# A conditioned four-layer block on eight cores: other landings, gathers before matrices, lag powers on the modulation, one broadcast load, new instruction orders

### What is the reference?

```python
x = x + einsum('bnh,boh->bno', x, W[id7]) + b[id7]                # L0: a 512x512 matrix per batch
h = relu(x @ w1[id8] + b1[id8])                                   # L1: an adapter per batch
y = x + h @ w2[id8] + b2[id8]
x = x + layernorm(y) * gamma[id8] + beta[id8]
ctx   = causal_ema(x, tau_ctx)                                    # L2
wg    = sigmoid(concat([x, ctx]) @ Wg.T + bg);  gated = x * wg
mod   = 0.5 + sigmoid(gelu(x @ Wn1.T + bn1) @ Wn2.T + bn2)        # (b, t, 32)
traces[d] = causal_ema(gated * mod[..., d], tau_raws[d])
temporal  = sum_d traces[d] * softmax(blend, 0)[d]
gate = sigmoid(temporal @ Wtemp.T + btemp)
soma = gelu(x @ Wsoma.T + bsoma)
x = x + layernorm((soma * gate) @ Wout.T) * gamma + beta
x = x + zX * lap_x(x) + zY * lap_y(x) + zR * x * (1 - x)          # L3, reflecting borders
```

### What does the change do?

Landings: the raw halves of Wg lie where prod and the second W0 landing are, batch 2's W0 lies where acc will be (so its gather waits for nothing), and batch 3's W0 uses the first landing again. Loads: x comes in the order 0, 1, 3, 2; the ctx half of Wg waits for the second half of batch 1's W0; then Wn1, Wsoma, the x half of Wg, Wtemp, the last LN vectors, Wout. The last gamma and beta come by one broadcast load and not by the vector gather and two spreads. The power of the decay for lag j is multiplied into the modulation (`ms`, one part per lag) and not into the blend (`vj`, eight copies); so one product covers all lags of a tile. All five lists of calls are in a new order.

```diff
-        vj = sb("vj", [P, Q, C], f32r)
+        blend_r = sb("blend_r", [P, C], f32r)
-        ms = sb("ms", [P, 2, T], f32r)
-        msh = sb("msh", [P, W2], f32r)
+        ms = sb("ms", [P, sum(TILE_COLS)], f32r)
-        W0_AT = 2 * [w0_land[:, 0], w0_land[:, 1]]
+        W0_AT = [w0_land[:, 0], w0_land[:, 1], work[:, plan["acc"][0]:plan["acc"][0] + CC * C], w0_land[:, 0]]
-        MATRICES = [(wg[C:2 * C], wg_r[:, :, CC:2 * CC], 1.0, R0), (wg[0:C], wg_r[:, :, 0:CC], 1.0, R1),
+        MATRICES = [(wg[C:2 * C], wg_r[:, :, CC:2 * CC], 1.0, R1), (wg[0:C], wg_r[:, :, 0:CC], 1.0, R3),
                     (wsoma, wsoma_r, 1.0, R0), (wtemp, wtemp_r, 1.0, R2), (wout, wout_r, 0.5, R3)]
 # load_matrix
                 if n == WG_CTX:
-                    sp.wait_ge(S["w0_loaded_0_0"], 16)
-                if n == SOMA:
-                    sp.wait_ge(lo_made[WG_CTX], CC)
-                if n >= TEMP:
-                    sp.wait_ge(S["l0_done"], 2 * (n - TEMP + 3))
+                    sp.wait_ge(S["w0_loaded_1_1"], 16)
+                elif n == OUT:
+                    sp.wait_ge(lo_made[WG_X], CC)
+                else:
+                    sp.wait_ge(S["l0_done"], {WG_X: 4, SOMA: 6, TEMP: 8}[n])
+            def load_out_vectors():
+                rows = vec_rows[vec_rows.shape[0] - VECS:vec_rows.shape[0] - VECS + 2].rearrange("(o r) c -> o (r c)", o=1)
+                sp.dma_start(gamma_beta_t[:, :], rows.to_broadcast([P, 2 * C])).then_inc(S["out_vectors_loaded"], 16)
 # SyncE's list
             load_ids()
+            load_x(0)
             load_x(1)
+            load_x(3)
             load_x(2)
-            load_x(0)
-            load_matrix(WG_X)
             load_matrix(WG_CTX)
-            load_x(3)
-            load_matrix(TEMP)
             load_wn1()
             load_matrix(SOMA)
+            load_matrix(WG_X)
+            load_matrix(TEMP)
+            load_out_vectors()
             load_matrix(OUT)
 # gather_w0
-                if b >= 2:
-                    pool.wait_ge(S["l0_done"], 2 * (b - 2) + half + 1)
+                if b == 3:
+                    pool.wait_ge(S["l0_done"], 2)
 # ScalarE
-            def mod_on_lo_rows(p):
+            def mod_on_lo_rows(p, w):
...
+                for k_, j in enumerate(W_TILES[w]):
+                    a_.activation(ms_part(w, k_), m_q.rearrange("p (r t) -> p r t", r=2)[:, :, 0:NK * (Q - j)], ACT.Copy,
+                                  scale=alpha_lo[:, j:j + 1]).then_inc(S["msh_ready"], 1)
-            def vj_hi_part(j):
...
+            def blend_hi():
+                act.wait_ge(S["blend_copied"], 1)
+                a_.activation(blend_r[:, :], blend_n[:, :], ACT.Copy).then_inc(S["blend_hi"], 1)
 # end of ScalarE's list
-            root_table()
             deviation(2)
+            diagonals()
             square(2)
             deviation(3)
             lap_scaled()
             square(3)
             whole_copy()
+            root_table()
 # VectorE
-            def vj_lo_part(j):
...
+            def mod_split(p, w):
+
+                for k_, j in enumerate(W_TILES[w]):
+                    dve.wait_ge(S["msh_ready"], Q * p + TILE_ENDS[w] - len(W_TILES[w]) + k_ + 1)
+                    part = ms_part(w, k_)
+                    v_.scalar_tensor_tensor(part, m_q.rearrange("p (r t) -> p r t", r=2)[:, :, 0:NK * (Q - j)], alpha_j[:, j:j + 1],
+                                            part.bitcast(f32), ALU.mult, ALU.subtract).then_inc(S["ms_ready"], 1)
 # TensorE, chunk_weights
-                at_ = 0
-                for j in W_TILES[w]:
-                    width = NK * (Q - j)
-                    for a in (2 * half, 2 * half + 1):
-                        ins = mm(RING[n % 2][:, at_:at_ + 2 * width], vj[:, j, a * P:(a + 1) * P], ms[:, :, 0:width],
-                                 start=True, stop=True)
-                        at_ += 2 * width
+                cols, at_ = TILE_COLS[w], sum(TILE_COLS[:w])
+                for a in range(2):
+                    o = (2 * half + a) * P
+                    ins = mm(RING[n % 2][:, a * cols:(a + 1) * cols], blend_r[:, o:o + P], ms[:, at_:at_ + cols], start=True, stop=True)
 # TensorE's list, the early part, as it stands after
+            warm_up(1)
             ids_broadcast()
+            warm_up(2)
+            warm_up(0)
             x_turn(0)
             blend_turn()
             x_turn(1)
             x_turn(2)
+            x_turn(3)
             l0(0, 0)
+            l0(0, 1)
...
+            gate_ctx(0, 0)
+            gate_ctx(0, 1)
+            hidden(3)
+            mod_hidden(0)
+            adapter(3)
+            mod(0)
+            gate_x(0, 0)
+            mod_turn(0)
+            chunk_weights(0, 0)
+            chunk_weights(0, 1)
+            gate_x(0, 1)
+            soma_part(0, 0)
```

More of the change, by code:

```diff
@@ L31, in cond_resid_kernel @@
     NT = 2 * len(W_TILES)
+    TILE_COLS = [2 * NK * sum(Q - j for j in js) for js in W_TILES]
+    TILE_ENDS = [sum(len(js) for js in W_TILES[:w + 1]) for w in range(len(W_TILES))]
     N_ADD = 2 * (Q - 1)
@@ L134, in cond_resid_kernel, with ms_part @@
         amath = sb("amath", [P, 2, C], f32r)
-        ms = sb("ms", [P, 2, T], f32r)
-        msh = sb("msh", [P, W2], f32r)
+        ms = sb("ms", [P, sum(TILE_COLS)], f32r)
+        def ms_part(w, k_):
+            at_ = sum(TILE_COLS[:w]) + 2 * NK * sum(Q - j for j in W_TILES[w][:k_])
+            return ms[:, at_:at_ + 2 * NK * (Q - W_TILES[w][k_])].rearrange("p (r t) -> p r t", r=2)
         R0 = work[:, plan["acc"][0]:plan["acc"][0] + CC * C].rearrange("p (a c) -> p a c", a=CC)
@@ L451, in _ @@
             gather_w0(2, 0)
+            gather_w1(1)
+            gather_w0(2, 1)
             x1_plus_beta(0)
-            gather_w0(2, 1)
-            gather_w1(1)
+            gather_w0(3, 0)
+            gather_w0(3, 1)
             gather_w1(2)
-            gather_w0(3, 0)
             rstd1(0)
-            make_rows_mat()
-            gather_w0(3, 1)
             x1_plus_beta(1)
+            rstd1(1)
             x1_plus_beta(2)
             gather_w1(3)
-            rstd1(1)
-            mask_spread()
+            rstd1(2)
+            x2_plus_beta(0)
+            x1_plus_beta(3)
             lo_part(TEMP, 0)
-            rstd1(2)
             lo_part(TEMP, 1)
-            x1_plus_beta(3)
+            x2_plus_beta(1)
             rstd1(3)
+            lo_part(TEMP, 2)
             state_weights(0)
-            lo_part(TEMP, 2)
+            lo_part(TEMP, 3)
             state_weights_lo(0)
+            state_weights(1)
             add_terms(0, 2)
@@ L496, in _ @@
             add_terms(1, 8)
+            x2_plus_beta(2)
+            x2_plus_beta(3)
             state_weights(3)
@@ L744, in _ @@
-            vj_hi_part(1)
-            vj_hi_part(2)
+            x1_turned(1)
+            copy_ln(3)
+            relu(1)
+            x_turned(3)
+            copy_ln(4)
+            copy_ln(5)
+            x2_hi(0)
             hi_part(WG_CTX, 0)
-            x_turned(3)
+            blend_hi()
             hi_part(WG_CTX, 1)
-            vj_hi_part(3)
             hi_part(WG_CTX, 2)
-            vj_hi_part(4)
-            copy_ln(3)
+            mod_weights()
+            x1_turned(2)
             hi_part(WG_CTX, 3)
-            x1_turned(1)
@@ L755, in _ @@
[L755 to L758, removed]
-            copy_ln(6)
[L760 to L772, removed]
+            x2_turned(0)
+            relu(2)
@@ L773, in _ @@
+            x2_hi(1)
+            x2_turned(1)
+            copy_ln(6)
             copy_ln(7)
             hi_part(SOMA, 0)
+            hi_part(SOMA, 1)
+            hi_part(SOMA, 2)
             x1_turned(3)
-            copy_ln(8)
-            mod_gelu(0)
-            relu(3)
-            hi_part(SOMA, 1)
-            copy_ln(9)
-            hi_part(OUT, 0)
[L782 to L790, removed]
+            hi_part(SOMA, 3)
+            hi_part(WG_X, 0)
+            hi_part(WG_X, 1)
+            hi_part(WG_X, 2)
+            hi_part(WG_X, 3)
+            relu(3)
+            mod_gelu(0)
+            mod_tanh(0)
+            mod_scaled(0)
+            mod_on_lo_rows(0, 0)
+            wg_tanh(0, 0)
+            mod_on_lo_rows(0, 1)
+            hi_part(TEMP, 0)
+            hi_part(TEMP, 1)
@@ L791, in _ @@
+            wg_tanh(0, 1)
+            hi_part(TEMP, 2)
+            hi_part(TEMP, 3)
+            mod_rows(0)
+            soma_gelu(0, 0)
+            mod_on_lo_rows(0, 2)
+            mod_on_lo_rows(0, 3)
+            mod_on_lo_rows(0, 4)
+            amat_hi(0)
+            x2_hi(2)
+            g_hi(0)
+            x2_turned(2)
+            hi_part(OUT, 0)
+            x2_hi(3)
             hi_part(OUT, 1)
             hi_part(OUT, 2)
-            wg_tanh(0, 1)
-            amat_hi(0)
-            hi_part(TEMP, 3)
@@ L796, in _ @@
[L796 to L799, removed]
+            hi_part(OUT, 3)
+            x2_turned(3)
             soma_gelu(0, 1)
-            g_hi(0)
```

(208 more changed lines are left out.)

151 lines of the change are left out of this document (62 added, 89 removed).

### What did one profiled run look like?

The page is one execution under the profiler, slowest core; times in us unless marked ns, Lnnn a source line. Parts: engine busy times, 40 slices in busy tenths (PEclk is TensorE's granted clock), DMA queues, the critical chain, the costliest instruction groups (busy, mean ns, idle before and its releaser), DMA issues.

```text
span 153.1 us, 2358 instructions; the slowest of 8 cores (150.3 to 153.1 us)
## 1 busy us (share of the span) xinstructions
PE 135.3 (88%) x826; PEld 108.0 (71%) x826; DVE 111.3 (73%) x218; ACT 70.6 (46%) x143; POOL 76.8 (50%) x100
## 2 busy tenths in 40 slices
PE   1099889999995999998899999899999999699990
PEld 1088364474694998997899869599997575587730
DVE  2780676699989495997766659983469698588683
ACT  3532987955694676235512335432052411264350
POOL 5770254876718100494889794357884601430020
PEclk9999999999999599999999999999999999999998
DMA  3899999879796000000000000000000000000303
GB/s 80 181 326 328 304 303 339 253 212 318 237 330 209 15 0 0 0 4 0 0 0 0 4 0 0 2 0 4 0 0 0 4 0 0 0 0 0 137 2 137
DMA packets 6381, 14.28 MB, mean 93 GB/s; under 512 B 674, under 2 KB 1186, under 8 KB 6370
## 3 DMA queue, kind: packets, MB, share of 16 engines
q1 hardware_dynamic: 4322, 7.60, 16.2%
q0 software_dynamic: 1776, 6.43, 13.3%
q10 hardware_dynamic: 272, 0.11, 0.4%
HBM read 13.09 MB, written 1.05 MB: 92 GB/s over the span
## 4 chain that ended last, share of the span: by engine, by line
PE 62%; DMA 21%; DVE 10%; issue 3%; ACT 2%; POOL 1%; SPq 0%; POOLq 0%; DVEq 0%; ACTq 0%
PE bank L1316 28%; DMA work<-in_x 8%; DMA work<-in_L_cond_Wsoma 7%; PE bank L1526 6%; PE bank L1490 6%; DMA w_land<-in_w_rows,rows_t 6%; PE bank L1461 4%; PE bank L1347 3%; PE bank L1309 3%; PE bank L1504 2%; PE bank L1367 2%; DVE w_land L1066 1%; PE bank L1372 1%; DVE work L1142 1%; DVE x2h L1004 1%
## 5 line engine op out<-in xcount | busy, mean ns | idle before, releaser
L1316 PE MATMUL bank<-x2h,wg_r 128*128 128x256 f32 x192 | 24.9, 286 | 0.6 <-DVE x2h L1004 0.6
L1316 PEld LDWEIGHTS bank<-x2h,wg_r 128*128 128x128 f32 x192 | 24.2, 191 | 1.4 <-DVE x2h L1004 0.7
L429 POOL TENSOR_TENSOR work<-work 128x448 f32<-128x448 f32 (+6 forms) x28 | 21.5, 767 | 6.8 <-DVE work L1055 4.4
L1055 DVE TENSOR_TENSOR work<-bank,work 128x512 f32<-128x512 f32 (+7 forms) x32 | 13.2, 451 | 9.9 <-PE bank L1461 7.3
L1309 PE MATMUL bank<-ident,work 128*128 128x128 f32 x64 | 10.8, 296 | 5.4 <-DMA work<-in_x 4.6
L1347 PE MATMUL bank<-w_land,work 128*128 128x512 f32 x32 | 15.0, 592 | 0.0
L381 POOL TENSOR_TENSOR work<-work,scal 128x1 f32<-128x1 f32 x6 | 1.5, 253 | 26.2 <-DVE work L989 16.7
L1309 PEld LDWEIGHTS bank<-ident,work 128*128 128x128 f32 x64 | 8.1, 152 | 9.1 <-DMA work<-in_x 5.3
L1066 DVE TENSOR_TENSOR w_land<-bank,blend_n 128x512 f32<-128x512 f32 x16 | 10.8, 689 | 4.3 <-PE bank L1490 4.3
L1316 PE MATMUL bank<-th,wtemp_r 128*128 128x256 f32 x96 | 12.7, 288 | 1.3 <-DVE th L1078 1.3
L1316 PEld LDWEIGHTS bank<-th,wtemp_r 128*128 128x128 f32 x96 | 11.8, 188 | 2.6 <-issue 2.6
(11 more groups left out here) (194 smaller groups left out, 282.3 us busy)
## 6 DMA issues: line engine op xcount, KB each, us to landing
work<-in_L_cond_Wg SPq DMA_DIRECT2D x2, 1024.0 KB
work<-in_x SPq DMA_DIRECT2D x4, 256.0 KB, 3.3
w_land<-in_L_cond_Wtemp SPq DMA_DIRECT2D x1, 1024.0 KB, 7.2
work<-in_L_cond_Wsoma SPq DMA_DIRECT2D x1, 1024.0 KB, 10.8
w_land<-in_L_cond_Wout SPq DMA_DIRECT2D x1, 1024.0 KB, 9.7
out<-work SPq DMA_DIRECT2D x2, 256.0 KB, 2.1
out<-w_land SPq DMA_DIRECT2D x2, 256.0 KB, 2.2
prep<-in_L_cond_Wn SPq DMA_DIRECT2D x1, 256.0 KB, 7.7
```

Source lines behind the costliest of these rows:

```text
L429: g_.tensor_tensor(dst, dst, src, ALU.add).then_inc(S["acc_ready"], 1)
L1055: ins = v_.tensor_tensor(dst, src, g_q[p][:, 2 * half:2 * half + 2, :, 0:width], ALU.mult)
L1316: ins = mm(dst, weight[:, w_part, first_block + a, o * P:(o + 1) * P], act[:, x_part, a], start=(not onto and a + w_part + x_part == 0), s ...
```

### How fast was the old version?

| | us |
|---|---|
| median of 3 runs | 156.04 (154.7 to 157.15) |
| the profiled execution's own time | 154.83 |
| its span, slowest core (core 3) | 153.1 |
| spans of all cores | 150.3 to 153.1 |
| TensorE busy | 135.3 (88%) |
| VectorE busy | 111.3 (73%) |
| GpSimd busy | 76.8 (50%) |
| ScalarE busy | 70.6 (46%) |
| moved by DMA | 14.28 MB, nearly all before 50 us |

### Faster or slower?

New time over old: 1.068, so slower.

The kernel after takes 166.45 us (median of 10 runs, 164.79 to 169.25) where the kernel before takes 156.32; the ratio is 1.068, 95% interval 1.0605 to 1.0754. It is 6.8% slower. The ratio compares fast runs alone, and leaves out, among others, three of the kernel before at 167.2 to 168.7 us. The profiled execution took 166.44 us with a span of 164.7.

The account below looks back on a forecast made before the run. TensorE was taken as the limit from about 8 us (busy 135.3 of 153.1), transfers before that. 156.0 less 9.1 saved plus 3.5 of new waits gave 150.4, put at 151 for the new orders, range 146 to 156.5.

Parts of the forecast that it names:

- 3.5 us of new waits: Middle, ahead of the chunk weights: 14 more narrow power steps on each of VectorE and ScalarE add 3.5 us.
- 1.9 us of dropped products: Chunk weights: 40 products in place of 64 give the same columns; 24 dropped at 0.08 us each save 1.9 us.
- 4 us by the earlier gather: Start: matrix loads held back, so x and the first half of the gather land at 9.5 to 10.5 us, 4 earlier.
- 2.7 of waits: TensorE's 1.8 us wait for ScalarE's copy, behind a matrix still loading, and 0.9 us of small waits go.
- 0.5 of spreads: Two spreads of LN vectors go, saving 0.5 us.
- The square-root table: No longer loaded ahead of the tail; no row prices it, so it was left out of the sum.
- The rival that I named: Matrices arrive singly after 25 us; TensorE's waits for Wsoma, WG's first half and splits cancel the gain, clock falls: 157 us.

### Why was the prediction wrong?

It forecast 151 us (146 to 156.5), faster. Measured were 166.45, ratio 1.068 (1.0605 to 1.0754). Numbers by core below are of core 5, which was at full clock nearly throughout before (span 150.4 us) and after (156.7). A core is called cut when its granted clock goes to 0.81 and stays there.

- **The main cause.** TensorE waits in the middle of the kernel, from the first product with Wsoma to the first state product: 25.3 us after the change for 19.6 before. The powers of the decay, now on the modulation, put narrow VectorE steps ahead of and between the chunk weights, and GpSimd's additions hold these steps. Four of them took 5.34 us there; with GpSimd made to wait for them, the same four took 1.13 and the stretch 22.7. With the powers alone moved, on the kernel before, the stretch took 22.6: so 3.0 of the 5.7 us are shown for the powers themselves. The other 2.7 appear only together with the new landings and orders, which give GpSimd 20.6 us of work in the stretch for 16.2; that this additional work costs them is argued and was not tried. The kernel with the powers alone took 165.5 us (ratio 1.075, 1.0663 to 1.0837) with no core cut, but 4.5 us of that are one wait for narrow steps queued behind the building of the Laplacian matrix, a place that the change does not give them.
- **The steps that failed** are two terms of the sum. One is "I put 3.5 us of new waits there, half of the 7.2 us that the powers cost VectorE". No row gave that half, and it left out what runs beside the steps. Less the 1.9 us of dropped products, the sum had 1.6 us more from Wsoma on; it was 8.2 more, 5.7 up to the states and 2.5 behind them. The other is the gain ahead of Wsoma: 4 us by the earlier gather, 2.7 of waits and 0.5 of spreads, together 7.2. It was 2.0. The two misses, 6.6 and 5.2 us, are the whole distance between 5.6 us faster and 6.2 slower on a core at full clock.
- **What a narrow step costs.** The 16 steps took 766 ns each on average on the slowest core, 12.2 us in all, 11.4 more than the two steps that they replace. Of two widths, 64 columns took 1286 ns and 96 took 388, so the width does not set the time. The Trainium skill ("SBUF — State Buffer", section on the two separate sides) puts this down to a lock: VectorE with two SBUF inputs and a GpSimd instruction that reads SBUF share a port pair, and whoever starts first keeps it for the whole instruction. The trace agrees: the narrow steps read two SBUF inputs, while two steps of `chunk_terms`, with one input in PSUM and one of them 384 columns wide, took 0.75 us together beside GpSimd's additions. The kernel before had a trace of it too. Its eight 64x512 steps of the powers have a mean of 920 ns on the slowest core, but seven of them took 0.75 us and one 2.07, beside an addition of GpSimd; on core 5 none took more than 0.78. I took the mean as the step's own time.
- **Removing the lock did not give the time back.** With GpSimd held back the cores that are not cut went from 157.9 to 156.6 us, and with ScalarE's copy taken ahead as well to 156.1; the kernel before has 151.6. The wait moved from the chunk weights to a copy and then to the next parts of the modulation.
- **The gain of 4 us at the start** came in large part and did not last. The first gathered product began at 12.13 us for 15.44, 3.3 us earlier (1.6 to 5.3 over the eight cores), but the first ctx product came 0.9 us earlier and the first Wsoma product 2.0 us. In between TensorE met waits it had not had: 1.6 us for the blend's copy, and on other cores up to 2.9 us for an adapter's gather.
- **The 24 products dropped** paid as said: eight narrow ones at 0.98 us against four wide ones at 0.63, 0.09 us each.
- **The square-root table**, which the sum left out, cost nothing. Its load (1.28 us) ran in a wait of ScalarE and was done 1.3 us ahead of its first use, before and after the change alike.
- **The rest of the 10 us.** By the slowest core: the kernel before ends at about 154.1 us (155.9 by the ratio, less 1.75 between span and time), the slowest core not cut after the change at 160.2, the slowest of all at 164.7. So at least 6.1 us are waits and up to 4.5 the cut to 0.81 (the core that would be slowest is often a cut one). Of the waits, 2.5 us on core 5 lie behind the states, and with the powers back on the blend weights that part was no shorter (65.6 us, for 65.0 after and 62.5 before). In the trace there are waits of 1.2 us for the last chunk terms, 0.7 for a blended state and 1.0 plus 0.6 for rows of x, against 0.9 less for the split ahead of the products with Wtemp. I put them down to the new orders; that was read off the traces and not tried.
- **The rival that I named** (Wsoma and WG's first half too late, the clock falls, 157 us) had the fall of the clock but the wrong place and reason: Wsoma began 2.0 us earlier than before.
- **What stays open** is why pairs of cores are cut to 0.81. It came in 36 of 40 executions of the six kernels with the change's landings and orders, and in 9 of 40 of those with the old ones, all nine of the kernel before on one chip. Three of its first ten runs took 167.2 to 168.7 us and may have had the cut too; their clocks are not on record. It is not the stall (with products filled in: 6 of 6), not the powers (put back on the blend: 4 of 6; alone: 0 of 4) and not the early warm-ups (put back: 7 of 7; alone: 0 of 12). Landings and orders were not tried apart.

### What carries over to other kernels?

Before moving work from an early to a late stage, count what VectorE and GpSimd already do there together. A VectorE step with two SBUF inputs beside GpSimd can take as long as GpSimd's instruction (1286 ns for 64 columns here), so its columns do not price it, and a mean over several steps can hide one that was held. Where a wait is taken away, look for where it comes back: the stretch behind must be measured with it. Fewer matmuls bought with more small elementwise steps were a bad trade here, 1.9 us against 3.0 in one stretch alone.

### What did the runs show of the hardware?

The granted clock has a third value, 0.81. It comes to pairs of cores (0 and 1, 2 and 3, and so on), within 2 us of each other, from 22 to 24 us on (profiled in four of the kernels above) or, in the profiled execution of the kernel after, at 80 to 83 us, 2 to 4 us behind the return from 1.2 GHz. It then holds to the end, but for stretches at 0.5. Over all executions cut cores of the kernel after end 5 us later than the others (162.95 against 157.9, medians), those of the kernel before 13.7 us later (165.25 against 151.6), which fits a cut that comes earlier there; no such execution of the kernel before was profiled. The Trainium skill ("TensorE: Matmul & The Clock Gate", Part 1, "Seeing it yourself") has this level as a current limit that takes a whole die; the level agrees, but here a die often had one pair cut and the other at full clock.

Filling a stall with products nobody reads kept the clock at full level on most cores and was worth 0.3 us. Moving the warm-ups ahead in the kernel before brought a fall to 1.2 GHz between 12 and 19 us on all eight cores in the profiled execution, and the median core ended at 152.0 us for 151.6.
